# Attention scores by key block, P times V in four column tiles with Pool's pair sums, and routing in single steps

### What does this kernel compute?

```python
scores = einsum('bhqd,bhkd->bhqk', Q, K) / sqrt(32)
attn = softmax(scores, axis=-1)
ctx = einsum('bhqk,bhkd->bhqd', attn, V)
x = x + tanh(g_xattn) * (ctx @ w_o.T + b_o)
# then, on layernorm(x): softmax(x @ gate_w.T), top 2 of 8 experts,
# SwiGLU of width 1024 in each, scaled, added to x
```

### What was edited?

The score step no longer walks the four key blocks of one head: slot r of a group of four heads now does key block r of all four heads. P times V then takes, once a slot, four heads at one key block: four column tiles of 32, without the columns of ones. The row sums get matmuls of their own (a block of ones times `p_sum`, also in four tiles, twice a group), and Pool adds the exponentials of key blocks in pairs before them. The copies of V beside ones, on Pool, are gone. The sums and the outputs are staged once a group, the outputs in place, without a DMA. `o_pack` is gone; the reciprocal, the normalisation and the split of its result come later in the group. The routing's chain on DVE is cut into 13 pieces of one or two operations, one behind each maximum. Most tables of what runs at which step are shifted by three steps. The pieces of the routing not shown do the same operations as before, in order.

```diff
-        v_in = sb("v_in", [P, KB, HALF * HD])
-        v_ones = [sb(f"v_ones_{i}", [P, KB, HALF, 2 * HD]) for i in range(2)]
+        v_half = [sb(f"v_half_{i}", [P, KB, HALF * HD]) for i in range(2)]
-        p_exp = sb("p_exp", [P, 2, 2, KB, S])
-        staged = sb("staged", [P, 2, S])
-        o_pack = sb("o_pack", [P, 2, S])
+        p_exp = sb("p_exp", [P, GH, KB, S])
+        p_sum = sb("p_sum", [P, GH, 2, S])
+        staged_o = sb("staged_o", [P, 2, S])
+        staged_s = sb("staged_s", [P, S])
...
-        TAKE_LOGITS_AT, TURN_LOGITS_AT, SCORES_AT, EXP_AT, MASK_AT = [divmod(55 + n, KB) for n in range(5)]
-        RANK_AT, SLOTS_AT = (0, 3), (1, 1)
+        TAKE_LOGITS_AT, TURN_LOGITS_AT, SCORES_AT, EXP_AT = [divmod(58 + n, KB) for n in range(4)]
+        MASK_STEPS, SLOT_STEPS = 9, 4
+        ROUTE_AT = [62 + i for i in range(MASK_STEPS)] + [62 + MASK_STEPS + 3 + i for i in range(SLOT_STEPS)]
+        RANK_AT = divmod(62 + MASK_STEPS + 1 - KB * H, KB)
...
 Pool
-                if h in (1, 6) and not tail:
-                    ...
-                    pool.tensor_copy(v_ones[i][:, :, :, 0:HD], ...).then_inc(v_ready[i], 1)
-                        if h % GH == 1 and kb == 3:
+                        if h % GH == 2 and kb == 2:
                             ...
-                            pool.tensor_tensor(o_t[:], o_pack[:, part, :], recip_rows[:, part, :], ALU.mult)...
+                            pool.tensor_tensor(o_t[:], staged_o[:, part, :], recip_rows[:, part, :], ALU.mult)...
-                        if h % GH == 3 and kb == 0:
+                        if h % GH == 3 and kb == 2:
                             ...  # ot_lo
+                    if h % 2 == 1 and group_exists(b, (h - 2) // GH):
+                        presum(b, (h - 2) // GH, (h - 2) % GH // 2, kb)
+            def presum(b, n, a, j):
+                G = NG * b + n
+                pool.wait_ge(exp_done, STEPS * G + GH * (2 * a + 1) + j + 1)
+                at_least(pool, summed, 2 * (G - 1) + a + 1)
+                pool.sem_inc(group_begun, 1)
+                pool.tensor_tensor(p_sum[:, j, a, :], p_exp[:, j, 2 * a, :], p_exp[:, j, 2 * a + 1, :], ALU.add).then_inc(presummed, 1)
...
 ScalarE
-                        if kb == 0 and h % 2 == 0:
-                            at_least(act, pair_done, pairs_before(b, h - 2) - 1)
-                        act.activation(p_exp[:, (h - 2) // 2 % 2, h % 2, kb, :], st_ps[:, kb % 2, :], ACT.Exp, ...
+                        n, r = divmod(h - 2, GH)
+                        G = NG * b + n
+                        if kb == 0:
+                            at_least(act, pv_done, KB * (G - 1) + r + 1)
+                        if r % 2 == 0:
+                            at_least(act, presummed, 2 * GH * (G - 1) + GH * (r // 2) + kb + 1)
+                        act.activation(p_exp[:, kb, r, :], st_ps[:, kb % 2, :], ACT.Exp, scale=SCALE).then_inc(exp_done, 1)
+                    if kb == 3 and h % GH == 2 and group_exists(b, h // GH - 1):
+                        ...
+                        act.activation(staged_o[:, n % 2, :], pv_ps[:], ACT.Copy).then_inc(o_staged, 1)
+                    if kb == 1 and h % GH == 0 and group_exists(b, h // GH - 2):
+                        ...
+                        act.activation(staged_s[:], turn_ps[:], ACT.Copy).then_inc(sums_staged, 1)
-                    if kb == 2 and h % GH == 0 and group_exists(b, h // GH):
+                    if kb == 0 and h % GH == 1 and group_exists(b, h // GH):
                         ...  # m_rows
-                    if kb == 3 and h % GH == 2 and group_exists(b, h // GH - 2):
+                    if kb == 1 and h % GH == 3 and group_exists(b, h // GH - 2):
                         ...  # ot_hi
...
 DVE
-                    if h % GH == 0 and kb == 1 and group_exists(b, h // GH - 2):
+                    if h % GH == 1 and kb == 1 and group_exists(b, h // GH - 2):
                         ...  # reciprocal
-                        if (h, kb) == MASK_AT:
-                            route_mask(b)
-                    if (h, kb) == SLOTS_AT and past_first(b):
-                        route_slots(b - 1)
+                    for i, at in enumerate(ROUTE_AT):
+                        late, at = divmod(at, KB * H)
+                        if (h, kb) == divmod(at, KB) and (past_first(b) if late else not first) and batch_in(b, late):
+                            route(b - late, i)
...
 TensorE
-                        hw, w = (h - 2) % H, u - 2
+                        w = u - 2
+                        n, r = divmod(h - 2, GH)
+                        hw, blk = GH * (n % NG) + kb, slice(r * P, r * P + P)
...
-                    if kb == 3 and h % 2 == 1 and head_exists(b, h - 3):
-                        pair_values(b, h, h - 3, 0)
-                    if kb == 3 and h % 2 == 0 and head_exists(b, h - 4):
-                        pair_values(b, h, h - 4, 2)
+                    if kb == 2 and group_exists(b, (h - 3) // GH):
+                        group_values(b, (h - 3) // GH, (h - 3) % GH)
+                    if kb == 0 and h % GH == 2 and group_exists(b, h // GH - 1):
+                        group_sums(b, h // GH - 1, 0)
+                    if kb == 0 and h % GH == 0 and group_exists(b, h // GH - 2):
+                        group_sums(b, h // GH - 2, 1)
...
+            def group_values(b, n, r):
+                ...
+                pe.wait_ge(exp_done, STEPS * G + GH * r + GH)
+                for j in range(GH):
+                    cols = slice(HD * (first_head + j), HD * (first_head + j) + HD)
+                    last = pe.matmul(pv_ps[HD * j:HD * j + HD, :], v_half[half][:, r, cols], p_exp[:, j, r, :],
+                                     start=(r == 0), stop=(r == KB - 1))
+                last.then_inc(pv_done, 1)
+            def group_sums(b, n, a):
+                G = NG * b + n
+                pe.wait_ge(presummed, 2 * GH * G + GH * (a + 1))
+                ...
+                for j in range(GH):
+                    last = pe.matmul(turn_ps[HD * j:HD * j + HD, :], ones_f[:, 0:HD], p_sum[:, j, a, :],
+                                     start=(a == 0), stop=(a == 1))
+                last.then_inc(summed, 1)
```

More of the change, by code:

```diff
@@ L430, in attend_and_route @@
         v_begun = sem("v_begun")
-        pair_done = sem("pair_done")
+        pv_done = sem("pv_done")
+        presummed = sem("presummed")
+        summed = sem("summed")
+        sums_staged = sem("sums_staged")
         o_staged = sem("o_staged")
@@ L464, in attend_and_route @@
         stack_loaded = [sem(f"stack_loaded_{g}") for g in range(NG)]
-        v_loaded = sem("v_loaded")
-        v_ready = [sem(f"v_ready_{i}") for i in range(2)]
-        o_stacked = [sem(f"o_stacked_{i}") for i in range(2)]
+        v_loaded = [sem(f"v_loaded_{i}") for i in range(2)]
         sums_stacked = [sem(f"sums_stacked_{i}") for i in range(2)]
@@ L486, in head_exists, with batch_in @@
             return True
+        def batch_in(b, late):
+            return not isinstance(b, int) or b - late <= B
         def past_first(b):
             return not isinstance(b, int) or b >= 2
-        def pairs_before(b, h):
-            return PAIRS * b + h // 2
+        STEPS = GH * KB
         def groups_of_parity(b, n):
             return (NG // 2) * b + n // 2 + 1
-        def group_stacked(eng, stacked, each, G):
-            for w in range(2):
-                eng.wait_ge(stacked[w], each * (G + 1))
         def group_exists(b, n):
             return not isinstance(b, int) or 0 <= NG * b + n < NG * B
[L510 to L515, removed]
-        TAKE_LOGITS_AT, TURN_LOGITS_AT, SCORES_AT, EXP_AT, MASK_AT = [divmod(55 + n, KB) for n in range(5)]
-        RANK_AT, SLOTS_AT = (0, 3), (1, 1)
+        PROJECT_AT = [divmod(30 + 4 * t + g, KB) for t in range(TT) for g in range(NG)]
+        RESIDUAL_AT = [divmod(34 + 4 * t, KB) for t in range(TT)]
+        MOMENTS_AT, *NORM_AT = [divmod(47 + n, KB) for n in range(3)]
+        TURN_AT = [divmod(51 + k, KB) for k in range(KT)]
+        X2T_AT = [divmod(51 + k, KB) for k in range(KT)]
+        LOGITS_AT = divmod(56, KB)
+        TAKE_LOGITS_AT, TURN_LOGITS_AT, SCORES_AT, EXP_AT = [divmod(58 + n, KB) for n in range(4)]
+        MASK_STEPS, SLOT_STEPS = 9, 4
+        ROUTE_AT = [62 + i for i in range(MASK_STEPS)] + [62 + MASK_STEPS + 3 + i for i in range(SLOT_STEPS)]
+        RANK_AT = divmod(62 + MASK_STEPS + 1 - KB * H, KB)
         block = ctx.enter_context(nc.Block())
@@ L537, in run @@
                 slot(B, h)
-            for h in range(2):
+            for h in range(4):
                 slot(B + 1, h)
@@ L576, in slot, with stack_sums @@
                     sp.dma_start(x_res[:], x[c].rearrange("(t p) d -> p t d", p=P)).then_inc(x_res_loaded, 16)
[L577 to L590, removed]
+                def stack_sums():
+                    n = h // GH - 2
+                    part = n % 2
```

(174 more changed lines are left out.)

49 lines of the change are left out of this document (9 added, 40 removed).

### Where does the old version spend its time?

One profiled execution on the slowest core, in us unless ns is written; L12 is line 12 of the kernel. 1 busy time (PEld: TensorE's weight loads), 2 busy tenths in 40 slices (PEclk: granted clock), 3 DMA queues, 4 the chain that ended last, 5 costly groups with the idle time before them and its releaser, 6 DMA issues.

```text
span 4606.3 us, 73277 instructions
## 1 busy us (share of the span) xinstructions
PE 4392.1 (95%) x25418; PEld 3405.8 (74%) x25419; DVE 2010.6 (44%) x3935; ACT 1527.2 (33%) x2992; POOL 696.3 (15%) x542
## 2 busy tenths in 40 slices
PE   8999979999999999994999999999999999999999
PEld 7878834444444444442899999999999999999998
DVE  5555446666666666662323223233232232423322
ACT  2222224544444444441323223232232232323222
POOL 0000011222222222222102011102020020200100
PEclk9999979999999999996999999999999999999999
DMA  6666654544454455533212111213122131211111
GB/s 214 197 202 209 199 153 130 152 148 151 149 150 148 139 152 151 151 112 129 91 37 87 27 36 32 82 32 91 27 78 46 27 89 34 87 30 39 27 29 31
DMA packets 266601, 471.39 MB, mean 102 GB/s; under 512 B 47175, under 2 KB 67015, under 8 KB 266568
## 3 DMA queue, kind: packets, MB, share of 16 engines
q1 hardware_dynamic: 223528, 349.86, 25.9%
q0 software_dynamic: 43040, 121.13, 10.1%
HBM read 276.23 MB, written 176.82 MB: 98 GB/s over the span
## 4 chain that ended last, share of the span: by engine, by line
PE 52%; DMA 0%; DVE 0%; issue 0%; SPq 0%; ACT 0%; POOL 0%; ACTq 0%; POOLq 0%; DVEq 0%
PE up_ps L1365 11%; PE up_ps L1367 11%; PE up_ps L1366 11%; PE down_ps L1379 6%; PE down_ps L1381 6%; PE down_ps L1380 6%; PE turn_m_ps L1349 1%; DMA rows<-pad 0%; DMA xg<-rows 0%; DMA ident_m<-in_ident_dram 0%; POOL out_dram L1205 0%; DVE up_lo L1307 0%; ACT L1247 0%; ACT up_hi L1247 0%; SPq L1168 0%
## 5 line engine op out<-in xcount | busy, mean ns | idle before, releaser
L1365 PE MATMUL up_ps<-xt_hi,up_hi 128*128 128x256 f32 x4416 | 1237.4, 280 | 5.5 <-DVE up_lo L1307 5.5
L1367 PE MATMUL up_ps<-xt_lo,up_hi 128*128 128x256 f32 x4416 | 1233.0, 279 | 0.0
L1366 PE MATMUL up_ps<-xt_hi,up_lo 128*128 128x256 f32 x4416 | 1232.7, 279 | 0.0
L795 DVE TENSOR_REDUCE m_cols<-smax_ps 128x1 f32<-128x512 f32 x1024 | 671.9, 682 | 498.5 <-PE smax_ps L946 496.2
L1365 PEld LDWEIGHTS up_ps<-xt_hi,up_hi 128*128 128x128 f32 x4416 | 829.5, 188 | 9.1 <-issue 5.9
L1367 PEld LDWEIGHTS up_ps<-xt_lo,up_hi 128*128 128x128 f32 x4416 | 830.9, 188 | 0.0
L1366 PEld LDWEIGHTS up_ps<-xt_hi,up_lo 128*128 128x128 f32 x4416 | 826.7, 187 | 3.2
L722 ACT ACTIVATE p_exp<-st_ps 128x512 f32<-128x512 f32 x1024 | 593.0, 598 | 705.3 <-PE st_ps L954 694.4
L1326 DVE TENSOR_TENSOR h_raw<-gated_half,up_ps 128x256 f32<-128x256 f32 x552 | 232.2, 421 | 1119.3 <-ACT gated_half L1266 1119.2
L946 PE MATMUL smax_ps<-kst,qst 96*128 96x512 f32 x1024 | 477.8, 467 | 79.0 <-DVE m_cols L795 67.5
L1266 ACT ACTIVATE gated_half<-up_ps 128x256 f32<-128x256 f32 x552 | 211.5, 383 | 946.0 <-PE up_ps L1367 944.9
(11 more groups left out here) (176 smaller groups left out, 5095.3 us busy)
## 6 DMA issues: line engine op xcount, KB each, us to landing
xg<-rows SPq DMA_DIRECT2D x70, 512.0 KB, 4.0
qst<-q_parts SPq DMA_DIRECT2D x128, 256.0 KB, 3.9
kst<-k_parts SPq DMA_DIRECT2D x128, 256.0 KB, 3.8
up_raw<-in_w_dram POOLq DMA_DIRECT2D x32, 1024.0 KB, 7.0
ctx_raw<-in_ctx_t_dram SPq DMA_DIRECT2D x16, 1024.0 KB, 6.8
x_tok<-in_x_dram SPq DMA_DIRECT2D x16, 1024.0 KB, 9.3
k_parts<-kst_hi SPq DMA_DIRECT2D x64, 256.0 KB, 6.2
k_parts<-kst_lo SPq DMA_DIRECT2D x64, 256.0 KB, 5.8
```

The lines of the kernel that those rows point to most:

```text
L795: dve.tensor_reduce(m_cols[:, n % 2, KB * j + kb:KB * j + kb + 1], smax_ps[:, kb % 2, :], AX_X, ALU.max).then_inc(max_done, 1)
L1365: pe.matmul(out, up_hi[:, w, k, cols], xt_hi[:, k, :], start=(k == 0), stop=False)
L1366: pe.matmul(out, up_lo[:, w, k, cols], xt_hi[:, k, :], start=False, stop=False)
L1367: last = pe.matmul(out, up_hi[:, w, k, cols], xt_lo[:, k, :], start=False, stop=(k == KT - 1))
```

### How fast was the old version?

| | before |
|---|---|
| median of 3 runs | 4614.2 us (4613.18 to 4617.49) |
| profiled execution, its own time | 4608.01 us |
| span of its trace | 4606.3 us |
| granted TensorE clock, mean | 0.977 |
| TensorE busy | 4392.1 us (95%) |
| VectorE (DVE) busy | 2010.6 us (44%) |
| ScalarE (ACT) busy | 1527.2 us (33%) |
| GpSimd (Pool) busy | 696.3 us (15%) |
| from 1000 to 1500 us (attention): PE, DVE, ACT, Pool | 469.5, 318.5, 241.4, 116.2 us of 500 |
| `x_res` loads, one a batch: first and last | 703.6 and 2094.2 us |

### Faster or slower?

New time over old: 1.0125, so slower.

| | before | after |
|---|---|---|
| median | 4615.0 us | 4669.8 us (4668.8 to 4677.0) |
| span of the profiled execution | 4606.3 us | 4668.0 us |
| one batch of attention, (last load of `x_res` - first) / 15 | 92.7 us | 96.5 us |

The changed kernel is slower: the ratio is 1.0125, 95% interval [1.0109, 1.0141]. The stage in which it lies moved with it: 15 batches at 3.8 us more are 57 us of the 62 us by which the span grew.

A forecast was written before the change was run, and what follows sets the result against it. TensorE was taken to set the pace, DVE's maxima close behind. 6 + 5 - 1 - 1 - 2 = 7 us a batch, 112 us in sixteen, plus a few: 4614 less 116, about 4498 us, range 4425 to 4565 us.

The forecast's parts named there:

- P times V in four tiles: Attention, TensorE: sixteen blocks shrink from 1.86 to about 1.0 us, 14 us a batch; eight row-sum blocks add 8, net 6.
- The routing chain: Routing on DVE: TensorE's 3.79 us wait once a batch goes; single steps give back 5 us, less 1 us for themselves.
- Pool beside DVE: Attention: Pool's pair sums run half of the time and slow DVE; 1 us a batch, together with the less hidden maxima.
- the shorter cover of the maxima: Attention: the shorter P times V block hides less of DVE's maxima; 1 us a batch, together with Pool's pair sums.
- ScalarE waiting for the normalised output: Split of the normalised output: ScalarE may wait 1 to 2 us per group, partly hidden; 2 us a batch charged.
- the way to the other side: ScalarE waits 3 us at 64 groups, DVE costs 2 us a batch more: about 4720 us; chance of slower 0.06.
- The sum: Whole attention batch: 6 + 5 - 1 - 1 - 2 = 7 us gained, 112 us in sixteen batches.

### Why was the prediction wrong?

**The outcome and its main cause.** The change made the kernel slower, 4669.8 after 4615.0 us, ratio 1.0125 [1.0109, 1.0141], where 4498 us (4425 to 4565 us) was forecast. The main cause is Pool's pair sums. They keep Pool busy for 304 of 500 us of the attention stage (116 us before), and a small DVE operation with two inputs in SBUF takes as long as Pool's addition beside it: 1.28 us and not 0.15 us in the moments of the layernorm, about 1.1 to 1.2 us and not 0.2 us at several steps of the routing. TensorE then waits for the maximum behind them, and its clock falls to 1.2 GHz behind the longer waits. With the pair sums narrowed from 512 to 32 columns, and TensorE's work unchanged, a batch took 89.9 us and not 97.4 us (one run); all the loss against the kernel before (92.9 us) was gone, and 3 us more. The page "SBUF — State Buffer" of the Trainium skill, section "Who interferes with whom", has the rule: DVE and GpSimd share one port pair, which one of them holds for a whole instruction; a DVE tensor_tensor with both inputs in SBUF contends for it with a GpSimd instruction that reads SBUF, and on trn2 tensor_reduce never does. The traces agree: in the changed kernel the routing's reductions of data in SBUF took at most 0.19 us, also those that began beside an addition of Pool, and the 64 maxima a batch took 0.68 to 0.69 us on average in both kernels.

**P times V in four tiles.** Forecast: blocks of about 1.0 us and not 1.86 us, 14 us a batch gained, 8 us lost again to the row sums, net 6 us. Right: blocks and sums took 0.99 us each, net 6.0 us.

**The routing chain.** Forecast: cut into single steps, it no longer makes TensorE wait 3.79 us once a batch, and with the slow matmuls behind that wait 5 us come back, less 1 us for the steps. The wait did go. But the pieces, spread over the slots that Pool's sums fill, brought waits of their own: 1.1 us on average in slot 0 of every batch, and at the end of slot 1, behind two held-up pieces of 1.07 and 1.18 us and the reciprocal, 2.92 us in six of twelve batches. The 2.5 us in slot 12 stand behind the moments, which were never part of the chain. The gain showed only once Pool was out of the way: with all sums on TensorE, at about the TensorE time for values and sums that the kernel before had (16 blocks of 0.99 us and 8 of 1.85 us, 30.6 us, after 29.8 us), a batch was 88.6 us and not 92.9 us, and TensorE waited 0.6 us of it and not 5.1 us.

**Pool beside DVE: the step that failed.** The prediction saw a DVE operation of 32 columns take 1.16 us beside one of Pool, and that Pool would run half of the time, and charged 1 us a batch, together with the shorter cover of the maxima. Measured: 7.5 us for Pool alone, over seven times the term. Two things were missed. The held-up operations stand in chains of two or three between two maxima, so their delays add up to one wait of 2.5 us. And the price of such a wait is not its length: behind 2.49 us of waiting a P times V block took 1.72 us, not 1.06 us. The granted clock of the stage fell from 0.98 to 0.90, and 18.8 us of each batch ran at the half clock (5.1 us before), worth up to 6.8 us a batch. The prediction credited this effect where the routing's wait went away, and never charged it where new waits arose.

**The rows of maxima: a term that was missing.** They are copied at slot 1 of a group and no longer at slot 0, and are needed at slot 2 as before: four steps and not six. In one group of a batch their DMA stood behind the issue of four loads of the next heads' Q and K, went out 1.3 us after the copy and landed 4.0 us later, and TensorE waited 3.0 us. With these loads issued behind it, it went out at once and landed after 1.8 us; the kernel took 4620.1 us, ratio 1.0033 [1.0021, 1.0045], and a batch of the traced run, the fastest of eight, 4.1 us less.

**ScalarE waiting for the normalised output.** Forecast: 2 us a batch, and as the way to the other side up to 3 us in each group. In 500 us the trace of the changed kernel shows 0.2 us of it (7.6 us before). That was luck: held up by the rest, slots lasted 6 to 9 us in places, not 4, so that eight steps were long enough. In the faster kernels ScalarE did wait: 14.3 us in 500 us, up to 1.5 us each, with narrowed sums and the rows of maxima first, and 27.9 us, up to 2.6 us each, with all sums on TensorE. TensorE had no wait over 0.25 us for ScalarE there, so the charge of 2 us was too much even so. The kernel did end on the other side, but by this way not at all.

**The sum.** Without the two causes, pair sums narrowed and the rows of maxima first, a batch took 84.1 us. The prediction's sum implies 86 us (92.9 - 7), but this kernel is free of the long pair sums, and TensorE did not wait for ScalarE in it; the gains alone (6 + 5 - 1 = 10 us) imply 82.9 us. The 84.1 us hold 2.6 us of a new wait for the loads of K. So TensorE's work and the routing were priced about right together; the routing's part was not measured alone. What failed was the contention, the clock behind it, and the queue.

### What carries over to other kernels?

Before moving work to an idle engine, ask which small operations of another engine run beside it and what stands behind them; the idle engine's busy time is not the price. Price a wait of TensorE with the slow matmuls behind it, for new waits as well as for those removed. When a transfer's time between ready and needed is cut, as here from six steps to four, look at what its queue issues just ahead of it. And a wait that a slow kernel hides can come back in the faster one: ScalarE's did.

### What did the runs show of the hardware?

A Pool addition of 512 columns took 1.28 us, one of 32 columns 0.25 us. DVE operations of 0.15 to 0.19 us beside the long one took up to 1.30 us; when Pool had several in a row, two DVE operations in a row were held for one each. A DVE operation with one input in PSUM (`rt<-work_ps,carry`) kept its 0.18 us, also in the 6 of 13 cases in which it began beside one. One with its one input in SBUF was held too: the cast of the routing's mask took 1.18 us in the 7 of 13 cases in which it began beside a Pool operation, and 0.18 us in the others.

TensorE's clock fell behind single waits in an otherwise full stage. Waits of 2.5 us (moments, after the change) and of 3.8 to 4.0 us (routing, before it) were followed by the half clock in 12 of 12 batches each, those of 2.8 to 3.3 us for the rows of maxima in 8 of 12. Shorter ones are less sure: with narrowed sums alone, 36 waits for the rows, of 1.0, 2.1 and 1.7 us on average in the three slots, were followed by it 19 times; with the rows first as well, 24 waits for the loads of K, of 1.5 and 1.0 us on average in two slots, twice. In the routing's slots the half clock began in slot 1 in 10 of 12 batches and lasted 9.9 us on average: in some batches during the wait of 2.92 us, in others already after the wait of 1.1 us and a few below 0.5 us, and there the longer wait did not come, as TensorE itself had become slow. With all sums on TensorE, and no wait above 0.7 us in the stretch, the granted clock was 1.00. That the waits cause the fall rests on the runs in which they were taken away; a wait put in by itself was not tried.
